# The ternary weight quantizer's second pass on VectorE alone, in three steps a unit

**Profile.** One profiled execution on the slowest core, in us unless ns is written; L12 is line 12 of the kernel. 1 busy time (PEld: TensorE's weight loads), 2 busy tenths in 40 slices (PEclk: granted clock), 3 DMA queues, 4 the chain that ended last, 5 costly groups with the idle time before them and its releaser, 6 DMA issues.

```text
span 2854.6 us, 54769 instructions; the slowest of 8 cores (2836.7 to 2854.6 us)
## 1 busy us (share of the span) xinstructions
PE 2267.9 (79%) x17540; PEld 1285.9 (45%) x17540; DVE 1798.9 (63%) x3510; ACT 1585.5 (56%) x2185; POOL 764.8 (27%) x616
## 2 busy tenths in 40 slices
PE   4888776686478888898499999999983678788897
PEld 2434332242345555564244555555541445455553
DVE  3377788832578888887233444544433678888885
ACT  2577544460455555553138999999930655555551
POOL 2222556600012332235223222221100023322432
PEclk9999877788679999999699999999997889999999
DMA  6467455417301001101422000100028001110000
GB/s 202 155 222 237 126 164 163 150 47 246 127 30 36 29 34 45 38 31 45 148 88 75 16 17 16 46 2 2 2 97 276 34 16 45 45 45 38 31 31 30
DMA packets 103866, 230.26 MB, mean 81 GB/s; under 512 B 8226, under 2 KB 57508, under 8 KB 102564
## 3 DMA queue, kind: packets, MB, share of 16 engines
q1 hardware_dynamic: 103588, 226.75, 24.3%
HBM read 184.78 MB, written 41.94 MB: 79 GB/s over the span
## 4 chain that ended last, share of the span: by engine, by line
PE 38%; DVEq 19%; DVE 18%; issue 9%; ACT 6%; DMA 6%; POOL 2%; SPq 1%; ACTq 0%; POOLq 0%
PE f_y L1049 6%; PE s L470 6%; DVEq L1271 5%; DVEq L1281 4%; DVE T L1269 4%; PE o0b L492 4%; PE m0b L430 4%; ACT PR L609 4%; PE f_h L1033 4%; PE s L418 3%; PE o1b L492 3%; DVE HQ L1315 2%; PE m0a L430 2%; ACT T L1132 2%; DVE U L1272 2%
## 5 line engine op out<-in xcount | busy, mean ns | idle before, releaser
L609 ACT ACTIVATE PR<-s,LC 128x1024 bf16<-128x1024 f32 (+1 forms) x832 | 839.8, 1067 | 267.1 <-PE s L470 217.6
L1049 PE MATMUL f_y<-W2T,HQ 128*128 128x512 fp8e4 x2048 | 544.1, 395 | 138.3 <-DVE HQ L1315 120.3
L1033 PE MATMUL f_h<-XQT,W1T 128*128 128x258 bf16 x4096 | 582.5, 290 | 87.4 <-DVE U L1272 81.2
L1033 PEld LDWEIGHTS f_h<-XQT,W1T 128*128 128x128 fp8e4 x4096 | 415.9, 103 | 270.1 <-issue 130.8
L1198 POOL TENSOR_TENSOR HS<-HS,SB 128x1024 f32<-128x1024 f32 x128 | 332.5, 2626 | 339.5 <-ACT SB L1161 339.2
L1141 ACT ACTIVATE HS<-U 128x256 f32<-128x256 f32 x512 | 211.1, 412 | 335.2 <-DVE U L1272 330.2
L1132 ACT ACTIVATE T<-f_h,CONVB,CONVP 128x256 f32<-128x256 f32 x512 | 283.9, 554 | 164.0 <-PE f_h L1033 160.4
L470 PE MATMUL s<-QT,KT 64*128 64x512 bf16 (+3 forms) x1664 | 329.6, 392 | 40.6 <-ACT PR L609 37.4
L1269 DVE SCALAR_TENSOR_TENSOR T<-f_h,CONVP,T 128x256 f32<-128x256 f32 x512 | 245.6, 480 | 171.1 <-ACT T L1132 134.0
L1049 PEld LDWEIGHTS f_y<-W2T,HQ 128*128 128x128 bf16 x2048 | 200.0, 100 | 336.3 <-issue 192.6
L1272 DVE SCALAR_TENSOR_TENSOR U<-f_h,CONVP,T 128x256 f32<-128x256 f32 x512 | 247.5, 483 | 40.5 <-issue 2.6
(11 more groups left out here) (146 smaller groups left out, 2866.6 us busy)
## 6 DMA issues: line engine op xcount, KB each, us to landing
WU<-w SPq DMA_DIRECT2D x64, 512.0 KB, 5.4
AXIN<-w SPq DMA_DIRECT2D x64, 512.0 KB, 4.2
AXIN<-x SPq DMA_DIRECT2D x32, 512.0 KB, 5.4
AXIN<-xb SPq DMA_DIRECT2D x32, 512.0 KB, 5.6
WST<-wqkv SPq DMA_DIRECT2D x24, 512.0 KB, 7.0
xa<-AXIN SPq DMA_DIRECT2D x16, 512.0 KB, 3.5
XIN<-xa SPq DMA_DIRECT2D x16, 512.0 KB, 5.5
W1T<-w1q SPq DMA_DIRECT2D x8, 1024.0 KB, 16.3
```

The lines of the kernel that those rows point to most:

```text
L609: s.activation(free_ap(PR, (n % PRING) * 1024 + r * 128, w), free_ap(SC[n % 2], r * 128, w), AF.Exp, scale=0.125, bias=LC[:, 28 + c % 2:29 ...
L1033: mm = t.matmul(g["f_h%d" % (n % 3)][:, 0:XW], W1T[:, d * DH + ch * 128:d * DH + (ch + 1) * 128], XQT[:, x0 + d * XW:x0 + (d + 1) * XW], s ...
L1049: mm = t.matmul(g["f_y%d" % (2 * k + half)][:], HQ[:, (m % QRING) * TCH + k * 128:(m % QRING) * TCH + (k + 1) * 128], W2T[:, ch * D + half ...
```

**Starting point.**

- time, median of 3 runs: 2852.41 us (2851.83 to 2855.8)
- the profiled execution: its time, its span: 2856.08 us, 2854.6 us
- busy share of the span: PE, ACT, DVE, POOL: 79%, 56%, 63%, 27%
- second pass of the quantizer, first to last unit: about 303 to 581 us
- from 300 to 580 us: TensorE's projection waits for VectorE's eviction: 36.9 us in 16 waits
- the same: TensorE's weight load for the scores waits in its own queue: 52.0 us in 95 waits
- the same: GpSimd's ternary step waits for VectorE's second step: 75.7 us in 53 waits

**Computes.**

```python
def weight_quant(w):
    scale = 1.0 / jnp.clip(jnp.mean(jnp.abs(w)), 1e-05)
    return jnp.clip(jnp.round(w * scale), -1, 1) / scale

x = x + attn_a(layernorm(x), W_qkv, W_out)
x = x + ffn(layernorm(x), w1, conv_w, conv_b, w2)      # bit_linear with weight_quant(w1), (w2)
x = x + attn_b(layernorm(x), Wq, Wk, Wv, Wo, ...)
x = x + ffn(layernorm(x), w1, conv_w, conv_b, w2)
```

**Patch.** The third step of a unit (subtract MAGIC, write fp8) moves from GpSimd's `ternary` to VectorE, as a third instruction in `wclip`, behind a drain; VectorE now waits for the store that last used the fp8 buffer. The plan books 2400 ns instead of 1500 ns for a unit, takes the unit's input buffer as free 2500 ns after its start instead of 4200 ns, and places the store 2600 ns after it instead of 4300 ns. GpSimd's function and the semaphore between the two steps go.

```diff
         cost_of = dict(last, pjev=750, epi=650, nmax=450, bdiag=900, bmax=300, mask=400,
-                       wabs=1250, wscale=1000, wclip=1500)
+                       wabs=1250, wscale=1000, wclip=2400)
...
-                    at[n] = start + (1300 if n < NUNIT else 4200)
+                    at[n] = start + (1300 if n < NUNIT else 2500)
                     if work == ("wabs", NUNIT - 1):
                         wsum = True
                     if work[0] == "wclip":
-                        self.pool.append((start + 1500, "wter", work[1]))
-                        self.sp.append((start + 4300, "wst", work[1]))
+                        self.sp.append((start + 2600, "wst", work[1]))
...
-    def ternary(u):
-
-        p_.wait_ge(S["wclip"], u + 1)
-        if u >= 4:
-            p_.wait_ge(S["wst%d" % (u % 4)], 16 * (u // 4))
-        p_.tensor_tensor(g["WQ8"][:, (u % 4) * D:(u % 4 + 1) * D],
-                         g["AXIN"][:, (u % 4) * D:(u % 4 + 1) * D],
-                         free_ap(g["MAG"], 0, [[0, D]]), OP.subtract,
-                         saturate=False).then_inc(S["wter"], 1)
...
-        v.tensor_scalar(w, w, -1.0, MAGIC, OP.max, OP.add).then_inc(S["wclip"], 1)
+        v.tensor_scalar(w, w, -1.0, MAGIC, OP.max, OP.add)
+        if u >= 4:
+            v.wait_ge(S["wst%d" % (u % 4)], 16 * (u // 4))
+        v.drain()
+        v.tensor_scalar(g["WQ8"][:, (u % 4) * D:(u % 4 + 1) * D], w, MAGIC, None, OP.subtract,
+                        saturate=False
+                        ).then_inc(S["wter"], 1)
```

More of the change, by code:

```diff
@@ L698, in attn_pool @@
             bias(*w)
-        elif kind == "wter":
-            ternary(*w)
         elif kind == "qk":
@@ L1330 @@
              "oproj", "oadd", "ldu0", "ldu1", "ldu2", "ldu3", "wabe", "wabs", "wacc", "wsum",
-             "wclip", "wter", "wst0", "wst1", "wst2", "wst3", "lamsum", "lamexp", "lam", "lambc", "ovar", "opow", "ors"]
+             "wter", "wst0", "wst1", "wst2", "wst3", "lamsum", "lamexp", "lam", "lambc", "ovar", "opow", "ors"]
 FFN_SEMS = ["ldx0", "ldx1", "ldw1_0", "ldw1_1", "ldw1_2", "ldw1_3", "ldw2_0", "ldw2_1",
```

**Outcome.** The edit saved 1.5% of the run time.

The changed kernel takes 0.9852 of the time before (95% interval 0.9828 to 0.9876): from 2854.0 us, 42 us less; the executions behind the ratio took 2811.4 and 2812.0 us. Two more, of 2843.1 and 2951.8 us, are left out, since the cores of one die had a lower granted clock in them (0.87 and 0.83 against 0.91). The forecast was 15 us less, in a range from 2800 to 2872 us: the direction was right and the time lies in the range, but the gain is 2.8 times the forecast one.

The account below looks back on a forecast made before the run. VectorE was taken to set the pace from about 300 to 580 us. Its savings of 16 us in units and 14 us in masks, about half counted as path, gave -15 us: 2837 us, range 2800 to 2872.

Parts of the forecast that it names:

- That VectorE sets the pace in the quantizer's stretch, and that GpSimd's step stretches VectorE's: About 300 to 580 us: VectorE, 84% busy from 460 to 560 us, is the limit; GpSimd's third step slows its steps.
- Each of three steps at 0.75 us, 2.25 us a unit: Quantizer units on VectorE: without GpSimd's step beside them, three steps take 2.25 us instead of about 2.5 us.
- dear third step: VectorE's store to fp8 costs as much as the f32-to-bf16 pass, 1385 ns: 2.9 us a unit, 24 us more in all.
- Only half of VectorE's saving, 15 of 30 us, taken as path: Of VectorE's 16 + 14 us saved in units and masks, about half shortens the kernel: -15 us.
- 16 us were forecast: VectorE's 64 quantizer units: three steps of 0.75 us take 16 us less in all than the two steps before.
- 14 us were forecast: VectorE's attention masks: 56 masks, 673 ns each against 415 ns without GpSimd's step, give back 14 us.
- Nothing entered for the new order: Units booked at 2.4 instead of 1.5 us should spread into the underused stretch to 660 us; no microseconds given.
- fewer evictions stuck behind a cluster: VectorE's queue: with units spread by the new booking, fewer attention evictions wait behind clustered units; no size given.
- The strongest way to the other side, a dear third step and some ten units behind attention: After attention: residual loads wait for ten late units of 2.9 us, less the masks' 14 us: about 2868 us; slower 0.31.

**Why the prediction fell short.**

The forecast was 2837 us, 15 us less than before; the change gave 42 us. Their cause: GpSimd's subtraction no longer holds VectorE, worth 66 us (with the third step left out everywhere, the kernel took 0.9768 of the time before); VectorE pays back 35 us for doing the step itself (with the step moved and the order of the work kept, 0.989); and the new order of the units adds another 11 to 16 us (0.9852 against 0.989 for the whole change against the step alone; 0.9944 for the order alone).

That the 66 us are time in which VectorE is held is seen in its own instructions. From 300 to 640 us its units, its masks (72 in each kernel) and two tiny operations of the score bound took 209 us before and 137 us with the third step left out, 72 us less; the time fell by 66 us. GpSimd's shorter queue is a second way in which the removal can help, but a small one as far as the waits show: from 300 to 600 us ScalarE's wait for GpSimd's part of the score bound went from 13.2 to 4.5 us, 9 us at the most; in the changed kernel it is 13.4 us, no less than before. TensorE's granted clock rose with the change (0.76 to 0.85 from 300 to 560 us), and its own part of the gain was not measured.

Starts on the slowest core in single executions, in us, make the same sum. The first column is the last start of the product of attention's probabilities with V, the second the first feed-forward matmul:

| | last attention product | first feed-forward matmul | between |
|---|---|---|---|
| before | 628.8 | 742.4 | 113.6 |
| new order alone | 591.8 | 727.1 | 135.3 |
| third step on VectorE alone | 602.2 | 715.8 | 113.6 |
| both: the changed kernel | 566.3 | 700.3 | 134.0 |
| no third step, old order | 560.9 | 674.5 | 113.6 |

In the second column the order gives 15.3 us and the move 26.6 us; together that is 41.9 us, and the changed kernel shows 42.1: the parts add.

- *That VectorE sets the pace in the quantizer's stretch, and that GpSimd's step stretches VectorE's:* right. In the kernel before, a second step begun 0.55 us after GpSimd's subtraction took 2.21 us, ended 0.55 us behind it, and takes 0.69 us alone. Of the chain of work that ended last, followed back through the stretch from 300 to 560 us, the first three entries before the change are VectorE's, a unit's first step, the drain behind it and the drain behind an eviction, together 49%; after it the chain is spread over TensorE, ScalarE and VectorE (before, then after):

```profile
by line: DVE AXIN L863 17.3%; DVEq L864 16.3%; DVEq L745 15.4%; issue 11.7%; PE m0a L430 5.0%; DVEq L783 4.7%; DVEq L876 4.1%; DVE AXIN L865 3.3%; DVEq L753 2.6%; POOL WQ L666 2.2%; DVE NB L787 2.1%; ACT PR L609 2.0%; DVE LC L760 1.7%; DVEq
...
by line: PE m0a L429 13.1%; ACT PR L608 12.6%; issue 12.5%; DVE AXIN L850 10.3%; PE s L469 8.2%; DVEq L855 7.8%; PE o0a L491 4.6%; DVEq L851 4.4%; DVEq L732 3.9%; PE o1a L491 2.6%; DVEq L770 2.1%; DVE KT L731 1.8%; DVE AXIN L852 1.5%; DVE N
```

  With an idle subtraction on GpSimd put back beside the changed kernel, the first two steps went from 0.90 and 0.73 to 1.16 and 1.22 us and the kernel became some 70 us slower.
- *Each of three steps at 0.75 us, 2.25 us a unit:* nearly right, 0.895 + 0.726 + 0.716 = 2.34 us. The first step stays above 0.75 because GpSimd's squares still hold it at times: its median is 0.753, and the one from 315.44 us, beside a square from 315.39 us, took 1.54 us. The dear third step, bounded by another pass's mean of 1385 ns, didn't come: that pass has a median of 693 ns before the change, and the long ones seen began while an addition of GpSimd ran (2.77 us from 933.49 us, with GpSimd's additions from 933.36 us). The median or the minimum was the price to use, as the prediction did for the first step.
- *Only half of VectorE's saving, 15 of 30 us, taken as path:* wrong, the first step that failed. With the order unchanged, the move saves VectorE 8.6 us in the units (160.6 to 152.0 us, where 16 us were forecast), 11 us in the 72 masks up to 640 us (40.0 to 28.8 us; 14 us were forecast) and 7 us in two tiny operations of the score bound, which were not priced and dropped from 1476 and 1260 ns to about 150 and 220 ns: 27 us. That this is near the 30 us of the forecast is in part luck, since the units gave half of their price and the unpriced operations made up for it. The time fell by 31 us by the ratio (26.6 us by the starts in the table), so the saving came out whole. The other price is near: a step that is busy 46.4 us cost 35 us by the ratios and 41 us by the starts. The prediction halved the saving, though its own rows had VectorE busy 84%.
- *Nothing entered for the new order:* wrong, the second step that failed. The text named the gain (fewer evictions stuck behind a cluster) and gave it no microseconds. The waits of the projections for VectorE's eviction, 30 us in that stretch and told ahead of the prediction for a slightly longer one, were the row to price it: the new order alone cut them from 30.1 to 12.6 us and gained 16 us. How much of the 16 us is these waits stays open, for VectorE was also held less: the two steps of a unit fell from 2.51 to 2.33 us, 11.5 us over the 64 units, presumably because units that follow one another less closely meet the subtraction less often.
- *The strongest way to the other side, a dear third step and some ten units behind attention:* the second half came, at the feared price for each unit (20 us for seven, where 29 us were feared for ten), but it was outweighed. Seven units run after the last attention step, from 568 to 584 us, and the residual loads wait for them. VectorE's first 16 residual additions waited 35.9 us for these loads; the kernel with the old order and the three steps waited 19.6 us. The stretch between attention and the feed-forward block grew from 113.6 to 134.0 us, 20 us. The new order thus ends attention 36 to 37 us earlier and gives 20 to 22 us of it back.

The holding agrees with the Trainium skill, SBUF — State Buffer, section Who interferes with whom: VectorE's `tensor_scalar` in a two-port mode, or any VectorE instruction with two SBUF inputs while GpSimd reads SBUF, shares a port pair with GpSimd, and the later one fully blocks. The trace agrees on both kinds (the steps at 2.21 us, the masks with two SBUF inputs at 1.36 us against a median of 0.29 us). The same section exempts VectorE instructions with at most one SBUF input outside the two-port modes, and the trace agrees: the evictions, whose input is in PSUM, took 682 ns before and 687 ns after.

**What to carry to other kernels.**

Before handing an elementwise step to GpSimd to relieve VectorE, look at the minimum, median and maximum of VectorE's own instructions beside it: if the maximum sits at the length of GpSimd's instruction, the helper may be taking more than it gives; here one 1.9 us step of GpSimd cost 66 us over 64 units, about 1 us each, against 0.55 us for doing it on VectorE. Where an order is laid down at build time, the cost booked for a step matters too, here 11 to 16 us: booked at 1.5 us with 2.5 us needed, the units were packed so closely that TensorE's projections waited behind them. And where the chain of waits runs along one engine, a saving on that engine can come out whole, as here, where 27 us less of VectorE's work took 27 to 31 us off the time; to halve it, a row is needed that says why.

**What was not expected of the hardware.**

A VectorE subtraction from f32 to fp8 takes 693 ns at the least for 128 x 1024, the same as from f32 to f32. A VectorE operation of 2 x 1 elements with two SBUF inputs took 1476 ns in the mean (three from 300 to 580 us) beside GpSimd's long instructions, against 147 ns without them: the hold does not scale with the held instruction's size. GpSimd is barely slowed in return: its subtraction took 1.89 us in the median, 2.21 us where VectorE's first step had begun 0.28 us ahead of it, and 2.41 us at the most.
